# A recommendation tower on one core: the lower halves of two split weights made in ten pieces from PSUM, and the setup loads put behind the first indices

**Profile.** The page is one execution under the profiler, slowest core; times in us unless marked ns, Lnnn a source line. Parts: engine busy times, 40 slices in busy tenths (PEclk is TensorE's granted clock), DMA queues, the critical chain, the costliest instruction groups (busy, mean ns, idle before and its releaser), DMA issues.

```text
span 580.3 us, 19064 instructions
## 1 busy us (share of the span) xinstructions
PE 487.2 (84%) x8007; PEld 365.5 (63%) x8007; DVE 391.5 (67%) x674; ACT 323.4 (56%) x824; POOL 400.0 (69%) x420
## 2 busy tenths in 40 slices
PE   0478778998989999898988889988888888988766
PEld 0345456676767676767666676757666676856545
DVE  2787788767777767677676776667775776767510
ACT  1323655656665656656565656556565666555531
POOL 5777877777777777777777777777777777774000
PEclk9979889999999999999999999999999999999997
DMA  8111223232322222222223222322223222222100
GB/s 322 25 28 32 51 45 61 51 60 48 58 50 55 52 59 52 50 56 52 53 53 59 49 58 45 62 49 51 52 50 60 49 57 47 50 51 43 22 16 1
DMA packets 64984, 31.67 MB, mean 55 GB/s; under 512 B 45058, under 2 KB 57603, under 8 KB 64644
## 3 DMA queue, kind: packets, MB, share of 16 engines
q0 software_dynamic: 13312, 13.66, 13.6%
q1 hardware_dynamic: 51156, 13.80, 11.2%
q10 hardware_dynamic: 432, 3.01, 1.3%
HBM read 25.16 MB, written 5.25 MB: 52 GB/s over the span
## 4 chain that ended last, share of the span: by engine, by line
POOL 52%; issue 18%; PE 14%; DVE 7%; ACT 5%; DMA 2%; SPq 0%; ACTq 0%
POOL emb L280 52%; PE tower_bank L386 2%; PE tower_bank L406 2%; PE prod_bank L332 2%; DMA ids_sb<-in_ids 2%; DVE var L768 1%; PE y_banks L362 1%; PE gram_bank L432 1%; PE fold_bank L343 1%; ACT square L572 1%; PE tower_bank L416 1%; ACT fold_hi L611 1%; DVE prod L744 1%; DVE var L747 1%; PE gram_bank L373 1%
## 5 line engine op out<-in xcount | busy, mean ns | idle before, releaser
L280 POOL DMA_INDIRECT emb<-in_table,ids_sb x390 | 375.1, 962 | 118.9 <-issue 118.3
L507 ACT ACTIVATE std<-var,eps 128x32 f32<-128x32 f32 (+2 forms) x128 | 39.8, 311 | 153.3 <-DVE var L747 100.7
L744 DVE TENSOR_TENSOR prod<-prod_bank,emb 128x512 f32<-128x512 f32 (+1 forms) x64 | 37.8, 591 | 105.5 <-PE prod_bank L332 78.5
L343 PE MATMUL fold_bank<-fold_w,emb_n 128*128 128x192 f32 (+4 forms) x512 | 85.6, 311 | 14.5 <-DVE emb_n L763 14.0
L343 PEld LDWEIGHTS fold_bank<-fold_w,emb_n 128*128 128x128 f32 x512 | 78.6, 194 | 18.3 <-DVE emb_n L763 12.8
L768 DVE TENSOR_REDUCE var<-square 128x32 f32<-128x1024 f32 x64 | 78.1, 1220 | 10.6 <-ACT square L572 4.9
L739 DVE TENSOR_TENSOR tt<-y_banks,rstd 128x1024 f32<-128x1024 f32 x64 | 77.9, 1217 | 0.6
L332 PE MATMUL prod_bank<-gram_w,emb_t 128*128 128x128 f32 x416 | 62.9, 291 | 10.5 <-ACT emb_t L534 9.1
L332 PEld LDWEIGHTS prod_bank<-gram_w,emb_t 128*128 128x128 f32 x416 | 52.9, 196 | 21.7 <-ACT emb_t L534 21.6
L572 ACT ACTIVATE square<-y_banks 128x1024 f32<-128x1024 f32 x64 | 64.3, 1005 | 1.8 <-PE y_banks L362 1.8
L373 PEld LDWEIGHTS gram_bank<-tt 128*32 128x32 f32 x4096 | 44.6, 111 | 29.7 <-issue 27.8
(11 more groups left out here) (141 smaller groups left out, 952.1 us busy)
## 6 DMA issues: line engine op xcount, KB each, us to landing
emb<-in_table,ids_sb POOLq DMA_INDIRECT x390
bounce<-gram_s SPq DMA_DIRECT2D x64, 80.0 KB
pairs<-bounce SPq DMA_DIRECT2D x256, 20.0 KB
dense_in<-in_dense_t SPq DMA_DIRECT2D x16, 128.0 KB
wl_sb<-in_wl ACTq DMA_DIRECT2D x1, 1280.0 KB, 6.9
w_sb<-in_w ACTq DMA_DIRECT2D x1, 1280.0 KB, 10.9
w_sb<-in_w SPq DMA_DIRECT2D x1, 512.0 KB, 11.5
emb<-in_table,first_sb POOLq DMA_INDIRECT x26
```

Of the source, the lines that this page charges most:

```text
L280: pool.indirect_dma_start(emb[i % 2][:, k, h, :], None, table[:, :], bass.IndirectOffsetOnAxis(ap=at, axis=0)).then_inc(gathered[i % 2][m] ...
L343: mm = pe.matmul(fold_bank[:, c * PR:(c + width) * PR], merged(emb_n[:, k:k + 1, :, :]), fold_w[:, k, s0:s0 + width, :].rearrange("p s q - ...
L744: dve.tensor_tensor(merged(prod[:, c, :, :]), prod_bank[:, 0:len(CG[m]) * P], merged(emb[i % 2][:, c, :, :]), ALU.mult).then_inc(prod_done, 1)
```

**Starting point.**

| what | before |
|---|---|
| time, median of 3 runs | 580.26 us |
| the profiled execution: its time, its span | 582.14 us, 580.3 us |
| busy: TensorE matmul | 487.2 us (84%) |
| busy: VectorE | 391.5 us (67%) |
| busy: ScalarE | 323.4 us (56%) |
| busy: GpSimd | 400.0 us (69%), of it 375.1 in the 390 gathers of tiles 1 to 15 |
| the chain that ended last | GpSimd 52%, issue 18%, TensorE 14%, VectorE 7%, ScalarE 5% |
| stretch 530.00 to 580.30 us | GpSimd 0.94 us busy (one gather), TensorE 36.77 us |

**Reference program.**

```python
e = jnp.stack([tbl_0[ids[:, 0]], ..., tbl_25[ids[:, 25]]], axis=1)   # 2048 x 26 x 64, gathered rows
x = layer_norm(dense_t @ Wd.T, gd, bd)                               # 2048 x 128
y = layer_norm(jnp.einsum('bnd,ed->bne', e, Ws), gs, bs)             # 2048 x 26 x 128
y = layer_norm(jnp.einsum('bne,pn->bep', y, Wsi), gsi, bsi)
T = jnp.concatenate([x[:, None, :], jnp.swapaxes(y, 1, 2)], axis=1)  # 2048 x 33 x 128
Z = jnp.einsum('bnd,bmd->bnm', T, T)
Zflat = Z[:, TRIL_I, TRIL_J]                                         # 2048 x 528
z = layer_norm(Zflat @ Wl.T, gl, bl) * mask                          # 512 columns, 384 in use
h = jnp.concatenate([z, dense_t], axis=1)
h = jnp.maximum(h @ W_top1 + b_top1, 0.0)
h = jnp.maximum(h @ W_top2 + b_top2, 0.0)
return h @ W_top3                                                    # 2048 x 1
```

**Patch.** The loads: SyncE issues the load of the first indices, waits until it has landed, and then issues its other loads; ScalarE's queue waits for the same before its three loads.

The lower parts: each is made in five pieces of 128 x 512, ten in all. For each piece TensorE multiplies the upper part by minus the identity into `tower_bank`, which lies in PSUM, and VectorE computes 64 times the weight plus that product. So the second source of VectorE's operation moves from SBUF to PSUM. The pieces are placed three to a quarter, one in each of three slots of `q` 3 to 5 and the last one in `q` 6.

```diff
+PIECES = {q: range(3 * (q - 3), min(3 * (q - 2), 2 * RK)) for q in range(3, 7)}
 ...
             sp.dma_start(first_sb[:], first).then_inc(s_first, 16)
+            sp.wait_ge(s_first, 16)
             sp.dma_start(a_sb[:], pack_a).then_inc(s_pack_a, 16)
 ...
+            def upper_piece(n):
+                pe.wait_ge(highs, n // RK + 1)
+                pe.wait_ge(s_w1_ready, 1)
+                await_(pe, parts, n)
+                pe.matmul(tower_bank[:], minus[:], (wl_hi, w1_hi)[n // RK][:, n % RK, :], start=True,
+                          stop=True).then_inc(highs_ps, 1)
+
+            def pieces(q, slot):
+                for n in PIECES.get(q, ())[slot:slot + 1]:
+                    upper_piece(n)
+
             def first_part(q):
                 if (i := late_tile(q, LAG_INTERACT)) is not None:
                     if i == 0:
-                        pe.wait_ge(s_w1_ready, 1)
-                        pe.wait_ge(parts, 1)
+                        pe.wait_ge(parts, 2 * RK)
                     interact(i, (0,))
                 if (i := late_tile(q, LAG_HIDDEN1)) is not None:
-                    if i == 0:
-                        pe.wait_ge(parts, 2)
                     hidden1(i, (0,))
 ...
                     first_part(q)
+                pieces(q, 0)
                 if q < QUARTERS:
                     g_product(q)
 ...
                     second_part(q)
+                pieces(q, 1)
                 if q < QUARTERS:
 ...
                     fold(q)
+                pieces(q, 2)
 ...
+            act.wait_ge(s_first, 16)
             act.dma_start(b_sb[:], pack_b).then_inc(s_pack_b, 16)
 ...
-            def low_part(n, low, w, high):
-                dve.wait_ge(highs, n + 1)
-                dve.scalar_tensor_tensor(out=low[:], in0=w[:], scalar=float(UP), in1=high[:], op0=ALU.mult,
-                                         op1=ALU.subtract).then_inc(parts, 1)
+            def low_part(q, slot):
+                for n in PIECES.get(q, ())[slot:slot + 1]:
+                    w, low = ((wl_sb, wl_lo), (w1_sb, w1_lo))[n // RK]
+                    dve.wait_ge(highs_ps, n + 1)
+                    dve.scalar_tensor_tensor(out=low[:, n % RK, :], in0=w[:, n % RK, :], scalar=float(UP),
+                                             in1=tower_bank[:], op0=ALU.mult, op1=ALU.add).then_inc(parts, 1)
 ...
+                low_part(q, 0)     # after the quarter's var1
 ...
+                low_part(q, 1)     # after the quarter's emb_n
 ...
-                if q == 3:
-                    low_part(0, wl_lo, wl_sb, wl_hi)
-                if q == 4:
-                    low_part(1, w1_lo, w1_sb, w1_hi)
+                low_part(q, 2)     # at the end of the quarter
```

More of the change, by code:

```diff
@@ L192, in build_tower @@
             sem(n) for n in ("wsi_ready", "wsi_copy", "wsum_ps", "fold_ready", "wd_ready", "bias_ready"))
-        s_mix_ready, s_mix_ps, s_wl_ready, s_b1_ps, s_w1_ready, highs, parts = (
-            sem(n) for n in ("mix_ready", "mix_ps", "wl_ready", "b1_ps", "w1_ready", "highs_made", "parts_made"))
+        s_mix_ready, s_mix_ps, s_wl_ready, s_b1_ps, s_w1_ready, highs, highs_ps, parts = (
+            sem(n) for n in ("mix_ready", "mix_ps", "wl_ready", "b1_ps", "w1_ready", "highs_made", "highs_ps", "parts_made"))
         gathered = [[sem(f"gathered{n}_{m}") for m in range(NQ)] for n in range(2)]
```

**Predicted.** The prediction took GpSimd's 416 unpaused gathers to set the pace, so time counts only where a gather starts late or runs long. It summed 580.3 - 4.7 - 1.0 = 574.6 us, range 572.6 to 577.6.

**Effect.** The edit saved 0.78% of the run time.

The changed kernel takes 576.09 us (median of five runs, 575.47 to 577.08). Its ratio to the kernel before is 0.9922, with a 95% interval of 0.9907 to 0.9937: 4.2 us less. Run once more beside other kernels it took 575.39 us against 580.83 us of the kernel before, a ratio of 0.9905 (0.9882 to 0.9928). The page after shows a profiled execution with a span of 575.3 us and a time of 577.08 us, the longest of the five; that of before, with 582.14 us, was above its own median too. So the two spans are read for where time went, the medians for how much.

What follows compares the result with a forecast made beforehand.

Steps and rivals of the forecast that it cites:

- The two long gathers are caused by VectorE's two sources in SBUF: GpSimd's gathers of 3.47 and 3.14 us: VectorE's lower parts, reading two SBUF sources, keep GpSimd from a path to SBUF.
- That they cost 4.7 us: GpSimd's two long gathers: pieces with one source in PSUM should remove 2.53 + 2.20 = 4.7 us.
- The indices land 1.0 us sooner: Start: the offset addition waits for indices until 4.34 us; loaded alone they come 1.0 us sooner, and all gathers too.
- The tower, delayed by late loads and pieces, has 400 us to catch up, so its delay is free: Tower behind the gathers: other loads land about 2 us later, pieces cost VectorE about the same; 400 us to catch up.
- The tail is left alone: After the last gather starts, at 530 us: about 50 us of tower for the last samples, unchanged.
- The rival, GpSimd waiting for free buffers and 583 us: Late loads and ten TensorE-VectorE hand-overs delay the tower; GpSimd waits, some 3 us beyond the gain; slower by over 0.5%: 0.03.

**Why the prediction was right, and what it missed.**

The forecast was 574.6 us, 1.0% faster; measured were 576.09 us, 0.8% less than the kernel before, and 0.95% less in a second comparison. That the forecast lies so near is in part luck. In the profiled pair of executions the gathers end 6.89 us sooner, 1.2 us more than the 5.7 us that it counted, and 1.8 us of that were lost behind the last gather, where it counted nothing.

The main cause: GpSimd issues 416 gathers without a pause, so whatever lengthens one of them delays all later ones. Two operations of VectorE of 2.8 us, with both tensor sources in SBUF, held up one gather each (3.47 and 3.14 us instead of 0.94). Beside the ten pieces, with the second source in PSUM, no gather is held up. The ten pieces alone took the kernel from 580.83 to 577.25 us; the new order of the loads alone to 579.09 us.

- **The two long gathers are caused by VectorE's two sources in SBUF: right.** With the ten pieces' second source put back into SBUF (and the addition made a subtraction again), six of ten stalled a gather, 1.94 us in all; with it in PSUM a piece that ran beside a gather's start left it at 0.95 us. Another operation with both sources in SBUF, `pairs_lo`, held up all 54 gathers that started well within it in eight traces. The forecast gave no share to the cutting: by that one execution, short pieces alone remove 2.8 of the 4.7 us. In time the source's place is not seen by itself: 577.22 us with it in SBUF (ratio to the kernel before 0.9914 to 0.9960) can't be told from the changed kernel (0.9907 to 0.9937).
- **That they cost 4.7 us: right for the profiled execution, somewhat high in general.** They cost 4.0 us in the execution with the loads alone, where one gather started later within the operation. Small stalls elsewhere, of the same kind, came out 0.42 us smaller, so that shorter gathers bring 5.15 us in the profiled pair.
- **The indices land 1.0 us sooner: too small.** The offset addition came 1.74 us sooner. The load takes 1.83 us from issue to landing when no other load of the setup runs beside it; with the other loads the addition had started 3.6 us after that issue.
- **The tower, delayed by late loads and pieces, has 400 us to catch up, so its delay is free: only just, and not for the reason given.** This is the weak step. Late loads and pieces hardly delayed it in the profiled executions: the scaling of quarter 8 of 64 starts at 98.19 us (101.19 us in a second execution), before at 99.60 us. The pieces took VectorE 6.7 us, 1.1 us more than the two operations, and of the other loads Wl came 3 us later, but the indices of the other tiles 3.4 us sooner. What the forecast overlooked is that the gathers run away from the tower by all that they gain. Measured from the end of a quarter's gathers to the start of its scaling, the tower was 14.5 us behind at quarter 8 before the change and 19.5 us (22.8 us in the second execution) after it, and it gains 1.15 to 1.3 us a tile. It had caught up soon after quarter 32 before and needs until quarter 52 to 60 now. By this estimate, gathers that end sooner still would soon bring little.
- **The tail is left alone: not quite.** In the profiled pair the gathers end 6.89 us sooner and the span is 5.1 us shorter. Of the rest, 1.28 us were lost at quarter 56, where TensorE waited 1.69 us for late rows and then ran at 0.62 and 0.53 of its clock. With six unread matmuls ahead of that wait the clock stayed at 1.00 and the last quarter started 6.36 instead of 7.61 us behind; but with the ten pieces alone it stayed at 1.00 as well, without them, so that the matmuls kept it up is not shown. The other 0.53 us come from the clock in the last two tiles, whose 60 matmuls took 10.33 us instead of 9.80. Both losses come and go: a second execution of the changed kernel had neither.
- **The rival, GpSimd waiting for free buffers and 583 us: did not occur.** GpSimd's only wait over 0.3 us after the change is that for the first indices, although the tower was 19.5 to 22.8 us behind at quarter 8.

How much of the 6.89 us a usual execution loses stays open: with the six unread matmuls the changed kernel took 575.70 us and without them, beside it, 575.39 us, a difference smaller than either's scatter, and one execution of the changed kernel showed a span 6.9 us under that of before.

The rows of quarter 56 came late in the changed kernel, with the pieces alone, with some of the tower's matmuls left out of tiles 0 to 9 and with the six unread matmuls, but not in the kernel before and with the new order of the loads alone. The traces suggest why, though no run tested it. In the eight traces TensorE waited over 0.15 us for the first quarter of a tile 22 times. Eighteen times it could start 1.51 to 1.68 us after the last gather's end. The other four are these, 2.33 to 2.68 us, and only in them a load of instructions of 8 KB began between that end and the landing. The pieces add instructions, and with them this load falls at quarter 56; in the two kernels without pieces it does not. Why the clock then fell in two of the four, and why it falls at other places in the tail, was not found.

**What to carry to other kernels.**

Where an engine issues work without a pause from start to end, look in the timeline for its rows that last longer than the rest, and at what began just ahead of them on another engine; here two rows of 416 held 4.7 us. If VectorE and GpSimd meet, give VectorE's operation a source in PSUM, or at least cut it, since only a gather that starts within it is held up. In this kernel `pairs_lo` is left to be treated so, worth 1.05 us of gathers in the profiled execution. Before counting such a gain in full, see how far the second-slowest chain is behind and how much it gains per tile: it becomes the limit as soon as it no longer catches up.

**What the runs showed of the hardware.**

A gather that is held up ends 0.81 to 0.82 us after VectorE's operation has ended, in the two cases before the change (67.08 to 67.89 us, 76.76 to 77.58 us) and in all six with both sources of the pieces in SBUF. Since a free gather takes 0.94 us, it is held near its beginning, by this estimate about 0.94 - 0.81 = 0.13 us after its start; no run shows one that was held later. With the loads alone, a gather that was 0.27 us under way when the operation of 2.76 us began took 0.94 us.

Two tensors in SBUF are not the only case. VectorE's scalings of Wl and W1 in the setup, one tensor and a column of factors, all in SBUF, held up all 20 gathers that started well within them in the eight traces; in the changed kernel the longest gather, 1.29 us, is one of these.

TensorE's clock at the same place differs between executions and kernels. After a wait of 1.69 us it fell to 0.62 and 0.53, and after one of 2.08 us, with some of the tower's matmuls left out of tiles 0 to 9, to 0.50; after one of 1.79 us, with the pieces alone, it stayed at 1.00; with 1.15 us of unread matmuls ahead of 0.78 us of wait it stayed at 1.00. The 60 matmuls of one hidden layer took 3.54 to 6.26 us by it.

Rows came late where a load of instructions ran while they were on their way. In the four cases at quarter 56 the rows could be used 0.9 to 1.2 us after the load of 8 KB had ended; that it held them up is read from this alone.
